# A decoder layer on one core: carried logits by a key state, and another order in the first and last steps

**Profile.** How to read it: one execution, slowest core, us unless ns; L and a number is a source line. 1 busy time by engine, 2 the same in 40 slices (tenths; PEclk the granted TensorE clock), 3 DMA queues, 4 the chain that set the end, 5 groups by cost and what they waited for, 6 DMA issues and landing times.

```text
span 379.3 us, 8930 instructions
## 1 busy us (share of the span) xinstructions
PE 367.8 (97%) x3382; PEld 332.4 (88%) x3382; DVE 288.4 (76%) x565; ACT 220.0 (58%) x399; POOL 170.0 (45%) x141
## 2 busy tenths in 40 slices
PE   8999999999999999999999999999989999999994
PEld 6789897998899899899989989988877889989893
DVE  4588797699699969979978996898576578483745
ACT  4999569556457445564645645666463355472640
POOL 2023136655474475456547447435743293240403
PEclk9999999999999999999999999999999999999999
DMA  7758120110011001011001103100000001010011
GB/s 235 222 163 282 30 57 2 29 55 2 3 32 51 0 28 55 0 28 55 0 0 28 55 0 113 56 2 2 0 3 2 0 2 55 3 47 10 1 57 55
DMA packets 9320, 17.25 MB, mean 45 GB/s; under 512 B 1360, under 2 KB 3792, under 8 KB 8912
## 3 DMA queue, kind: packets, MB, share of 16 engines
q1 hardware_dynamic: 9296, 16.92, 13.6%
HBM read 14.82 MB, written 2.10 MB: 45 GB/s over the span
## 4 chain that ended last, share of the span: by engine, by line
PE 83%; DVE 7%; issue 3%; ACT 3%; POOL 2%; DMA 1%; POOLq 0%; SPq 0%; DVEq 0%; ACTq 0%
PE bank L489 20%; PE bank L649 10%; PE bank L642 10%; PE bank L429 7%; PE bank L386 5%; PE bank L574 5%; PE bank L591 4%; PE bank L347 3%; PE bank L480 2%; PE bank L443 2%; PE bank L419 2%; PE bank L446 2%; PE bank L444 2%; PE bank L462 1%; PE bank L410 1%
## 5 line engine op out<-in xcount | busy, mean ns | idle before, releaser
L1616 POOL TENSOR_TENSOR rr<-rvar,Half 128x24 f32<-128x24 f32 x8 | 33.4, 4173 | 19.9 <-DVE rvar L1344 19.9
L1147 ACT ACTIVATE hid<-bank,B 128x512 f32<-128x512 f32 x32 | 22.0, 687 | 31.3 <-PE bank L642 30.9
L1337 DVE TENSOR_TENSOR work_c<-bank,Mask 128x512 f32<-128x512 f32 x48 | 30.3, 685 | 10.8 <-PE bank L574 10.8
L649 PE MATMUL bank<-W2h,hidh 128*128 128x256 f32 x128 | 36.5, 285 | 0.1
L649 PE MATMUL bank<-W2h,hidl 128*128 128x256 f32 x128 | 35.9, 281 | 0.0
L649 PE MATMUL bank<-W2l,hidh 128*128 128x256 f32 x128 | 35.9, 280 | 0.0
L1189 DVE TENSOR_TENSOR hidl<-hid,hidh 128x512 fp32r<-128x512 f32 x32 | 22.9, 727 | 15.7 <-ACT hidh L1149 15.6
L642 PE MATMUL bank<-x2Th,W1h 128*128 128x512 f32 x64 | 25.8, 404 | 0.0
L649 PEld LDWEIGHTS bank<-W2h,hidh 128*128 128x128 f32 x128 | 24.1, 188 | 1.8 <-issue 0.9
L912 ACT ACTIVATE x<-x1b,nmB,rsB 128x256 f32<-128x256 f32 x16 | 8.7, 593 | 28.5 <-POOL nmB L1603 28.5
L642 PE MATMUL bank<-x2Th,W1l 128*128 128x512 f32 x64 | 25.2, 394 | 0.0
(11 more groups left out here) (242 smaller groups left out, 1345.5 us busy)
## 6 DMA issues: line engine op xcount, KB each, us to landing
work_c<-in_x_feat SPq DMA_DIRECT2D x8, 256.0 KB, 3.0
cT<-in_c_feat SPq DMA_DIRECT2D x8, 256.0 KB, 2.9
xres<-in_x_tok SPq DMA_DIRECT2D x8, 256.0 KB, 2.7
W<-in_w SPq DMA_DIRECT2D x2, 1024.0 KB, 6.5
xTp<-in_x_feat SPq DMA_DIRECT2D x7, 256.0 KB, 2.6
out_rows<-xo SPq DMA_DIRECT2D x3, 512.0 KB, 2.6
work_b<-in_rope SPq DMA_DIRECT2D x1, 1024.0 KB, 6.0
out_rows<-xo SPq DMA_DIRECT2D x4, 128.0 KB, 2.0
```

The lines of the kernel that those rows point to most:

```text
L649: last = mm(down_out(n, t), h[:, f % HR, t * P:(t + 1) * P], w, start=f == 0 and m == 0 and (t % 2 == 0 or not whole), stop=f == NF - 1 an ...
L1147: activation(hid[:, f % HR, :], bank[up_bank(n, f)][:], ACT.Gelu, bias=B1[:, f:f + 1]).then_inc(s_h, 1)
L1337: v.tensor_tensor(quarters(Sb[n % RS], 4), quarters(bank[banks[n % len(banks)]][:], 4), causal_four, ALU.mult).then_inc(s_Sb, 1)
L1616: g.tensor_tensor(rr[:, 0:EARLY], rvar[:, 0:EARLY], Half[:, 0:EARLY], ALU.pow).then_inc(s_rr, 1)
```

**Timings so far.**

| | before |
|---|---|
| median of 3 runs | 380.99 us (380.97 to 381.16) |
| the profiled execution | 381.12 us |
| its span | 379.3 us |
| TensorE (PE) busy | 367.8 us, 97% of the span |
| VectorE (DVE) busy | 288.4 us, 76% |
| ScalarE (ACT) busy | 220.0 us, 58% |
| GpSimd (POOL) busy | 170.0 us, 45% |
| share of TensorE in the chain that ended last | 83% |
| granted clock of TensorE | 0.999 |

**Task.**

```python
def step(carry, inp):
    hk, hv = carry
    q_t, k_t, v_t, s_t, g_t = inp
    ge = jnp.exp(g_t)
    hk = hk * ge[:, :, None, :] + k_t[..., :, None] * s_t[..., None, :]
    logits = jnp.einsum('bhk,bhkm->bhm', q_t * scale, hk)
    p = jax.nn.softmax(logits, axis=-1)
    hv = hv * ge[..., :, None] + s_t[..., :, None] * v_t[..., None, :]
    o_t = jnp.einsum('bhm,bhmv->bhv', p, hv)
    return ((hk, hv), o_t)
...
q = _swish((x @ Wq).reshape(b, t, H, K))
k = _swish((x @ Wk).reshape(b, t, H, K))
v = (x @ Wv).reshape(b, t, H, V)
f = jax.nn.log_sigmoid((x @ Wf).reshape(b, t, H, M)) / GATE_LOGIT_NORMALIZER
s = 1.0 - jnp.exp(f)
o = _gsa_recurrence(q, k, v, s, f, scale=K ** (-0.5))
...
x = _layernorm(x + _L0_attn_ref(...), axis=-1)
x = _layernorm(x + _L0_xattn_ref(...), axis=-1)
x = _layernorm(x + _L0_ffn_ref(...), axis=-1)
```

**Modification.** The first chunk's share in the second chunk's logits is no longer made from unmasked scores. The keys of the first chunk are transposed to token-major (`kt`, two transposes and a ScalarE copy of 256 columns), multiplied by `kb01` to a state of keys by slots (`Hk`, whose off-diagonal heads stay zero), and the queries of the second chunk are multiplied by it, into the same PSUM range and ahead of the masked part. Four score matmuls of 64 rows and one ScalarE copy of 512 columns go, and each group has four logit matmuls in place of six.

In the first steps the split of the query and gate weights is cut in two, with the second half in the next step; the query swish stands ahead of `a_normed`, and `onT` is split ahead of the output weights. In the last step `rnm` is made ahead of `x1Tl`, the key rotation comes behind the split of `onT`, its sum behind the residual, and the transposes of kx behind `ffn_up(0, 3)`. GpSimd's second split of the down weights waits for the rotated query.

```diff
             def a_scores(i):
                 pe.wait_ge(s_k, i + 1)
                 pe.wait_ge(s_q, i + 1)
-                after(pe, s_on, i)
-                after(pe, s_onT, i)
-                for g in range(KK):
-                    for hh in range(2):
-                        r = slice(64 * hh, 64 * hh + 64)
-                        last = mm(bank[2 + hh][:, g * P:(g + 1) * P], kTs[r, g * T:g * T + P], qTs[r, g * T + P:(g + 1) * T],
-                                  start=True, stop=True)
-                last.then_inc(s_Sp, 1)
...
+            def a_keyT(i):
+                pe.wait_ge(s_k, i + 1)
+                pe.wait_ge(s_w_a, 2 * 16)
+                after(pe, s_on, i)
+                for g in range(KK):
+                    last = tr(bank[2][:, g * P:(g + 1) * P], kTs[:, g * T:g * T + P], Ident[:])
+                last.then_inc(s_ktp, 1)
+
+            def a_key_state(i):
+                pe.wait_ge(s_kt, i + 1)
+                pe.wait_ge(s_kb01, i + 1)
+                for g in range(KK):
+                    last = mm(bank[2][:, D + g * P:D + (g + 1) * P], kt[:, g * P:(g + 1) * P], kb01[:, g * P:(g + 1) * P],
+                              start=True, stop=True)
+                last.then_inc(s_Hkp, 1)
+
             def a_kbT(i):
-                pe.wait_ge(s_Sx, i + 1)
+                after(pe, s_onT, i)
                 transposes(bank[3], kb, s_kb, i + 1, s_kbTp)
 
             def a_logits(i, g):
                 if g == 0:
-                    pe.wait_ge(s_Sx, i + 1)
+                    pe.wait_ge(s_Hk, i + 1)
+                    for gg in range(KK):
+                        mm(bank[2][:, gg * D + P:(gg + 1) * D], qTs[:, gg * T + P:(gg + 1) * T], Hk[:, gg * P:(gg + 1) * P],
+                           start=gg == 0, stop=False, skip_group_check=True)
                     pe.wait_ge(s_Sm, 2 * i + 2)
-                    pe.wait_ge(s_kb01, i + 1)
+                halves_of = [[slice(c * D + g * P + hh * MA, c * D + g * P + (hh + 1) * MA) for hh in range(2)] for c in range(NC)]
                 for hh in range(2):
-                    m, m1 = (slice(c * D + g * P + hh * MA, c * D + g * P + (hh + 1) * MA) for c in range(NC))
-                    mm(narrow(2, g, 0, hh), Sm[:, hh, 2 * g * P:(2 * g + 1) * P], kb[:, m], start=True, stop=True, skip_group_check=True)
-                    mm(narrow(2, g, 1, hh), Sm[:, 2, (2 * hh + g) * P:(2 * hh + g + 1) * P], kb01[:, m],
-                       start=True, stop=False, skip_group_check=True)
-                    last = mm(narrow(2, g, 1, hh), Sm[:, hh, (2 * g + 1) * P:(2 * g + 2) * P], kb[:, m1],
+                    mm(narrow(2, g, 0, hh), Sm[:, hh, 2 * g * P:(2 * g + 1) * P], kb[:, halves_of[0][hh]], start=False, stop=True, skip_group_check=True)
+                for hh in range(2):
+                    last = mm(narrow(2, g, 1, hh), Sm[:, hh, (2 * g + 1) * P:(2 * g + 2) * P], kb[:, halves_of[1][hh]],
                               start=False, stop=True, skip_group_check=True)
...
                 if a is not None:
                     a_scores(a)
+                    a_key_state(a)
                 if b is not None:
                     b_v(b)
...
                 else:
                     a_decay(p)
+                    a_keyT(p)
                     b_k(a)
                     a_project(a)
...
             i = B - 1
-            b_kxT(i, 6)
             ffn_up(0, 2)
             ffn_down(0, 0)
             ffn_up(0, 3)
+            b_kxT(i, 6)
             b_x1T(i)
```

ScalarE:

```diff
-            def a_next(i):
-                act.wait_ge(s_Sp, 2 * i + 1)
+            def a_keyT(i):
+                act.wait_ge(s_ktp, i + 1)
+                after(act, s_Hkp, i)
+                activation(kt, bank[2][:, 0:D], ACT.Copy).then_inc(s_kt, 1)
+
+            def a_key_state(i):
+                act.wait_ge(s_Hkp, i + 1)
                 after(act, s_Lp, i)
-                activation(quarters(Sm[:, 2, :], 2), pair(2)[:, :, 0:T], ACT.Copy).then_inc(s_Sx, 1)
+                for hh in range(2):
+                    r = slice(64 * hh, 64 * hh + 64)
+                    last = activation(Hk[r, :].rearrange("p (g m) -> p g m", g=KK)[:, :, 64 * hh:64 * hh + 64],
+                                      bank[2][r, D:2 * D].rearrange("p (g m) -> p g m", g=KK)[:, :, 64 * hh:64 * hh + 64], ACT.Copy)
+                last.then_inc(s_Hk, 1)
```

VectorE and GpSimd:

```diff
                 if b is not None:
                     rope_k(b)
-                if late:
-                    split_bank(x1T, 5, s_x1Th, b, s_x1T)
                 if c is not None:
                     b_normed(c, 4)
-                if not late:
-                    split_bank(x1T, 5, s_x1Th, b, s_x1T)
+                if second:
+                    split_query_weights(1)
+                split_bank(x1T, 5, s_x1Th, b, s_x1T)
...
                 if late:
-                    b_rope(a, bank[5], s_bkp, kc, ks, 1, s_kcs, s_kxTp, s_Stp)
                     b_norm(b)
                 if a is not None:
                     split_bank(onT, 3, s_onTh, a, s_onT)
                 if late:
-                    b_rope_sum(a, s_kcs, kx, kc, ks, s_kx)
+                    b_rope(a, bank[5], s_bkp, kc, ks, 1, s_kcs, s_kxTp, s_Stp)
                     lower(0, 0)
                     a_residual(a, 7)
+                    dve.wait_ge(s_rsA, B)
+                    b_rope_sum(a, s_kcs, kx, kc, ks, s_kx)
...
             split_weights(1)
-            split_weights(2)
+            split_query_weights(0)
             forget(6)
             a_norm(0)
             scale_weights2()
+            p_swish(1, 6, s_thq, qTs, s_q)
             a_normed(0)
-            p_swish(1, 6, s_thq, qTs, s_q)
             p_swish(1, 5, s_thk, kTs, s_k)
+            split_bank(onT, 3, s_onTh, 0, s_onT)
             split_weights(3)
-            split_bank(onT, 3, s_onTh, 0, s_onT)
             a_keys(1)
             a_keys_next(1)
...
             b_gated(i - 1)
+            pool.wait_ge(s_qx, B)
+            pool.nop(nofuse=True)
             split_down_weights(1)
```

More of the change, by code:

```diff
@@ L107, in decoder_kernel @@
     work_a = sb("work_a", [P, 12 * PACK])
-    Sm = work_a[:, 0:3 * PACK].rearrange("p (n x) -> p n x", n=3)
+    Sm = work_a[:, 0:2 * PACK].rearrange("p (n x) -> p n x", n=2)
+    kt, Hk = work_a[:, 2 * PACK:2 * PACK + D], work_a[:, 2 * PACK + D:3 * PACK]
     eq, ek, ex, kb, kbT, lg, pe_x, paT = (work_a[:, n * PACK:(n + 1) * PACK] for n in range(3, 11))
@@ L190, in decoder_kernel @@
     s_kb, s_kb01 = sem("key_gain"), sem("key_gain_next")
-    s_Sp, s_Sm, s_Sx = sem("S_psum"), sem("S_masked"), sem("S_next_kept")
+    s_Sp, s_Sm = sem("S_psum"), sem("S_masked")
+    s_ktp, s_kt, s_Hkp, s_Hk = sem("k_token_psum"), sem("k_token_major"), sem("Hk_psum"), sem("Hk")
     s_kbTp, s_kbT = sem("kbT_psum"), sem("kbT")
@@ L205, in decoder_kernel @@
     s_gz, s_gt, s_gate = sem("gate_z"), sem("gate_tanh"), sem("gate")
-    s_qxTp, s_kxTp, s_qxT, s_qxP, s_kxT = sem("qxT_psum"), sem("kxT_psum"), sem("qxT"), sem("qxP"), sem("kxT")
+    s_qxTp, s_kxTp, s_qxT, s_kxT = sem("qxT_psum"), sem("kxT_psum"), sem("qxT"), sem("kxT")
     s_Stp, s_St = sem("state_psum"), sem("state")
@@ L220, in decoder_kernel @@
     s_bnF, s_mvF, s_rsF, s_xo = sem("bnF"), sem("mvF"), sem("rsF"), sem("xo")
-    s_vf = sem("varF_eps")
     def logit_bank(n):
@@ L530, in b_q @@
                 pe.wait_ge(s_x1T, i + 1)
-                pe.wait_ge(s_pwl, 6)
+                pe.wait_ge(s_pwl, 8)
                 project(bank[5], x1T, RQG2, s_bqp)
@@ L559, in b_scores @@
                     pe.wait_ge(s_kxT, i + 1)
-                    pe.wait_ge(s_qxP, i + 1)
                     after(pe, s_rgT, i)
@@ L608, in b_project @@
                 pe.wait_ge(s_rgT, i + 1)
-                pe.wait_ge(s_pwl, 7)
+                pe.wait_ge(s_pwl, 8)
                 pe.wait_ge(s_Hv, rows(i + 3))
@@ L752, in _ @@
             forget(2)
+            a_keyT(0)
             a_scores(0)
+            a_key_state(0)
             a_kbT(0)
@@ L770, in _ @@
             a_onT(0)
+            a_keyT(1)
             forget(7)
@@ L979, in b_qxT @@
                 for par in range(2):
-                    last = activation(qxP[:, :, :, par, :].rearrange("p g c t -> p (g c) t"), qp, ACT.Copy,
+                    activation(qxP[:, :, :, par, :].rearrange("p g c t -> p (g c) t"), qp, ACT.Copy,
                                       scale=Parity[:, par:par + 1])
-                last.then_inc(s_qxP, 1)
                 activation(qxT[:], bank[b].rearrange("p (g c t) -> p g c t", g=KK, c=NC)[:, :, 1, :],
@@ L1005, in split_x2 @@
                 if n == 0:
-                    act.wait_ge(s_Sp, 2 * B)
+                    act.wait_ge(s_Sp, B)
+                    act.wait_ge(s_Lp, B)
                 if n == 1:
@@ L1032, in step @@
                 if a is not None:
-                    a_next(a)
+                    a_key_state(a)
                 if p is not None:
@@ L1095, in step @@
                     a_gains(p)
-            act.wait_ge(s_half, 3)
```

(25 more changed lines are left out.)

**Estimate beforehand.** The prediction took TensorE's gapless chain from matmul to matmul to bound the loop. It summed 380.99 us + 0.5 us for seven loop steps - 1.7 us for the edges = 379.8 us, range 378.5 to 381.5 us.

**After the run.** The kernel now needs 1.0% less time.

The kernel after takes 376.89 us (376.61 to 377.18, 4 runs), the one before 381.01 us beside it. The ratio is 0.9899, 95% interval 0.9887 to 0.9912: 4.1 us less.

What follows compares the result with a forecast made beforehand.

Steps and rivals of the forecast that it cites:

- Key state in a loop step: Loop step on TensorE: raw sum of -0.2 us plus an uncovered wait, ending near +0.1 us a step.
- raw saving of 0.2 us a step: TensorE in a loop step: scores and logits removed against transposes, key state, carried product and changes of matmul kind added, -0.2 us.
- a wait of 0.3 us for x1Tl: Ahead of the query projection in a loop step: most of 0.43 us saved comes back as some 0.3 us of wait.
- the logits: Both logits halves in a loop step: each loses four of twelve instructions at 0.107 us, giving back 0.86 us.
- The key state costs nothing at the edges: First and last steps: the prediction counted gains there and listed no cost of the key state.
- the edges: First steps and last step: about -1.4 us from waits and perhaps -0.3 us from x1, entered as -1.7 us.
- The waits for onTl and rnm go, and that reaches the end: TensorE in first and last steps: nearly all of 1.2 us for onTl and 0.2 us behind rnm goes, about -1.4 us.
- x1 comes earlier in the last step: Last step: x1 comes earlier, perhaps -0.3 us more.
- GpSimd's wait was put at nothing: GpSimd's second split of the down weights: the prediction gave its added wait no term.
- the loop was given the wrong sign: Seven loop steps near +0.1 us each: claimed slower by near +0.5 us.

**Why the prediction was right and wrong.**

The measured outcome, 381.01 to 376.89 us, has four sources, which add up in the traces to 4.0 us, and the largest, 1.6 us, is one wait of GpSimd's. In the kernel before, VectorE's sum of the last row's rotated query ran into GpSimd's split of the down weights and took 2.18 us in place of 0.69 us, with TensorE waiting for it. The change makes GpSimd wait for the sum first. With that wait alone in the kernel before, the time fell by 1.4 us (ratio 0.9962, 0.9949 to 0.9975), and taken out of the kernel after, its trace gave back 1.46 us behind the last step. The first steps give 1.0 us (28.86 to 27.88 us from their third group of forget-gate matmuls to row 0's output projection), the order of the last step 0.9 to 1.0 us, and the loop with the key state 0.4 us (190.65 to 190.23 us).

**Key state in a loop step: the mechanism held, a size was off.** The prediction had a raw saving of 0.2 us a step on TensorE, and against it a wait of 0.3 us for x1Tl ahead of the query projection: +0.1 us a step, +0.5 us in all. The wait came, at 0.38 us, with VectorE's x1Tl ending at 145.09 and the projection starting at 145.15. The step still got 0.1 us shorter (31.93 to 31.82 us). The term that was mis-sized is the logits: it gave back 0.86 us for fewer matmuls and charged 0.43 us for the carried product, 0.43 us net. Measured, the two halves took 1.39 and 1.29 us before, with 0.15 us between the transposes and the first of them where TensorE stood for the masks (VectorE's masking ended at 143.32 us, the logits started at 143.37). After, they take 0.84 us each, with 0.45 us for the carried product, which starts without the masks: 2.83 to 2.13 us, 0.70 us net.

**The key state costs nothing at the edges: it did.** The prediction took the changes as separate and gave the key state no price in the first steps. With the key state alone and every order as before, the kernel took 381.13 us, ratio 1.000 (0.999 to 1.001): ahead of the second row's key transposes TensorE stood 1.35 us for keys that VectorE had put behind the query swish and the norm. The reordering of the first steps is also what takes this wait away: in the kernel after none is listed there. Another stays in it: TensorE stands 0.82 us ahead of the transposes of row 0's weights, for a softmax that ScalarE's table loads hold up and that the key state does not make earlier. With the new order of the first steps on either side, the key state costs 0.26 us there (27.62 to 27.88 us) and gives 0.62 us up to row 6 (190.85 to 190.23 us).

**The waits for onTl and rnm go, and that reaches the end: right, and a little undersized.** The prediction took 1.4 us for the waits listed and 0.3 us for an earlier x1, 1.7 us together; the first steps and the last step gave 2.0 us. With the first steps' order alone the time fell to 380.13 from 380.95 us, and with the last step's order alone to 379.91 from 380.94 us; in the traces the two are 1.0 us net (1.24 us, with 0.20 us coming back in the loop) and 0.9 us. The column of idle time undercounts a wait, because TensorE counts as busy until the modelled end of its last matmul. The forget-gate matmuls ahead of the wait for onTl started at 40.66 us and the next group at 43.37 us, where the same eight take 1.54 us up to the next group in the kernel after (40.56 to 42.10): 1.17 us lost, and 0.82 us listed. The 0.38 us ahead of the query projection in the kernel after stand in no line of the waits, and the idle time of that group of matmuls is 0.9 us for all eight rows.

**x1 comes earlier in the last step: it didn't.** From the output projection of row 7 to the transposes of x1 it took 6.53 us before and 6.55 us after. The key rotation's sum moved behind a wait for GpSimd's root, and so met GpSimd's next instruction. Before (VectorE's split, two SBUF inputs, and GpSimd's root and shift):

```profile
269.38 0.69 DVE L1189 TENSOR_TENSOR hidl<-hid,hidh 128x512 fp32r<-128x512 f32 x1
269.49 1.14 POOL L1600 TENSOR_TENSOR rsA<-rsA,Half 128x2 f32<-128x2 f32 x1 [0.22 <-DVE rsA L1236]
...
270.77 0.19 POOL L1603 TENSOR_TENSOR nmA<-nmA,rsA 128x2 f32<-128x2 f32 x1
```

After (VectorE's sum of the rotated key):

```profile
266.77 0.70 POOL L1631 TENSOR_TENSOR rsA<-rsA,Half 128x2 f32<-128x2 f32 x1 [1.10 <-DVE rsA L1264]
...
267.50 0.69 DVE L1346 TENSOR_TENSOR work_c<-work_c 128x512 f32<-128x512 f32 x1 [0.74 <-POOL rsA L1631]
...
267.62 0.63 POOL L1634 TENSOR_TENSOR nmA<-nmA,rsA 128x2 f32<-128x2 f32 x1
```

The root went from 1.14 to 0.70 us and the shift from 0.19 to 0.63 us, so the 0.44 us only moved.

**The steps that failed: GpSimd's wait was put at nothing, and the loop was given the wrong sign.** The prediction added +0.5 us for the loop and -1.7 us for the edges, and passed over the wait on GpSimd without a reason. The sign was in the profile of before: the longest interior wait of TensorE was 1.36 us, put down to "issue", so that no releaser's name pointed at it, and the VectorE sum that ended just before it took 2.18 us where the same line takes 0.69 to 0.86 us in the loop. Those 1.6 us (113.63 to 112.06 us behind the last step), the 0.9 us of the loop (+0.5 forecast, 0.4 gained) and the 0.3 us by which the edges were undersized (1.7 against 2.0 us) make 2.8 us by the traces; the miss by the times is 2.9 us.

What stays open: the first steps up to their fourth group of forget-gate matmuls scatter by up to 0.6 us between kernels with the same code there, as the first loads land. With the scatter between sets of runs this keeps the key state's own share, some 0.4 us net by the traces, below what the times resolve: with the new first steps alone the kernel took 380.13 us, and with the key state added 379.75 us, with overlapping intervals.

**What to carry to other kernels.**

Take every interior wait of the bounding engine, also one whose releaser is called "issue", and find the instruction that ended just before it; if that instruction takes longer than its fellows of the same line and shape, look at what the other engines ran beside it. A wait added to an engine that has slack can be the most valuable line of a change: here GpSimd's split came 1.5 us later in its row, and the stretch behind it got no longer for that. And look again in the kernel after: a saving on the bounding engine that ends ahead of a wait for another engine only makes that wait longer, as the 0.82 us in the first steps did. Before moving a sum of two SBUF operands to dodge one GpSimd instruction, see which GpSimd instruction it meets next.

**What the runs showed of the hardware.**

A VectorE sum of two SBUF operands (128x512, float32) took 0.69 us alone and 2.17 to 2.18 us in six kernels in which GpSimd's 2.36 to 2.37 us split of 128x1024 had started 0.7 us earlier. It ended 0.53 to 0.55 us after that split. VectorE's halved split of the query weights (128x512, two SBUF operands) still meets a GpSimd split in the first steps of the kernel after, and takes 1.63 us there and 0.68 us for its other half, a step later. The same holds the other way: a GpSimd root of two columns went from 0.70 to 1.14 us, and a multiplication of two columns from 0.19 to 0.63 us, when a 0.69 us VectorE instruction with two SBUF operands had started 0.11 to 0.12 us earlier. In the same places a root of eight columns went from 1.64 to 2.09 us, and a multiplication of 512 columns from 1.28 to 1.71 us, each behind such an instruction that had started 0.10 to 0.12 us earlier. So the price was 0.43 to 0.45 us whatever the length of the GpSimd operation, most of what was left of the 0.69 us beside it; the profile's spans on GpSimd are rough, but each of these comes out the same.

A masked-logits matmul with 64 columns cost 0.105 us an instruction and the key state's and carried product's with 128 columns 0.11 to 0.12 us (0.45 and 0.47 us for four), so on these shapes half the columns save next to nothing, and fewer instructions do.
